# Four graph layers on one core: how the blocks of the program end on GpSimd

## What was changed

All eight places where the program opens a block (20 blocks when it runs) pass an option. With it GpSimd ends the block with a plain drain and the semaphores, as the other engines do, without the drain of its descriptor queue. All waits inside the blocks stay as they are.

```diff
@@ -196,7 +196,7 @@
                      "g1": "L3_gnn_W1", "g2": "L3_gnn_W2"}
-            block = tmp.enter_context(nc.Block())
+            block = tmp.enter_context(nc.Block(no_gpsimd_drain=True))
```

## What the kernel has to compute

```python
edge_index = jnp.stack([src, dst])
x = _layernorm(x + _L0_gnn_ref(x, edge_index, edge_weight, W_l, b_l, W_r))              # mean of neighbours, relu
x = _layernorm(x + _L1_gnn_ref(x, edge_index, edge_type_16, W1, root1, b1, W2, root2, b2))  # two relational convolutions
x = _layernorm(x + _L2_gnn_ref(x, edge_index, W, b))                                      # (x @ W + b)[col] summed by row
x = _layernorm(x + _L3_gnn_ref(x, edge_index, W1, b1, W2, att_src, att_dst, b2))          # GCN, then attention

# the core of each of them
msgs = x[src]
summed = jax.ops.segment_sum(msgs, dst, num_segments=N)
out = (summed / count) @ W_l.T + b_l + x @ W_r.T
```

## Baseline

| what | us |
|---|---|
| time, median of 3 runs (7166.1 to 7181.62) | 7168.15 |
| time of the profiled execution | 7157.06 |
| its span | 7155.3 |
| GpSimd busy | 4877.6 (68%) |
| VectorE busy | 4448.9 (62%) |
| TensorE matmul busy | 4402.2 (62%) |
| ScalarE busy | 2570.0 (36%) |

### Its profile

One profiled execution on the slowest core, in us unless ns is written; L12 is line 12 of the kernel. 1 busy time (PEld: TensorE's weight loads), 2 busy tenths in 40 slices (PEclk: granted clock), 3 DMA queues, 4 the chain that ended last, 5 costly groups with the idle time before them and its releaser, 6 DMA issues. The chain is left out here.

```text
span 7155.3 us, 101761 instructions
## 1 busy us (share of the span) xinstructions
PE 4402.2 (62%) x20442; PEld 3133.2 (44%) x20442; DVE 4448.9 (62%) x12047; ACT 2570.0 (36%) x6398; POOL 4877.6 (68%) x4987
## 2 busy tenths in 40 slices
PE   5655455298997988889999985000078800003998
PEld 1211111166776767767667764000067700002666
DVE  7755455676877875559867765554346644454776
ACT  0133222164665223332255554444323300033555
POOL 0377677266776877778777676776767677776664
PEclk9655555589999999999999997555589955556999
DMA  1000000056997548975499966997779833367998
GB/s 18 6 2 2 6 2 2 14 163 188 310 308 230 144 142 301 306 252 144 131 377 395 365 193 203 309 310 243 210 253 312 294 108 102 96 195 232 368 357 299
DMA packets 568721, 1411.93 MB, mean 197 GB/s; under 512 B 166037, under 2 KB 324434, under 8 KB 568642
## 3 DMA queue, kind: packets, MB, share of 16 engines
q0 software_dynamic: 215840, 524.84, 25.6%
q1 hardware_dynamic: 296066, 578.31, 24.0%
q10 hardware_dynamic: 56736, 308.03, 10.5%
HBM read 940.06 MB, written 470.69 MB: 197 GB/s over the span
## 5 line engine op out<-in xcount | busy, mean ns | idle before, releaser
L1089 POOL DMA_INDIRECT in_n<-seg_d,ends_d x1955 | 1902.9, 973 | 720.6 <-issue 583.4
L1133 ACT COPY xT_n<-ps_n 128x512 f32<-128x512 f32 x975 | 509.1, 594 | 1480.6 <-PE ps_n L1106 1480.6
L1146 ACT ACTIVATE u_n<-u_n,scale_n 128x256 f32<-128x256 f32 x1564 | 796.6, 595 | 1.9 <-ACT u_n L1146 1.9
L1119 PE MATMUL ps_n<-w_root,xT_n 128*128 128x256 f32 x3128 | 763.6, 395 | 51.9 <-DVE u_n L1228 51.9
L1119 PE MATMUL ps_n<-w_g,xT_n 128*128 128x256 f32 x3128 | 759.1, 393 | 57.2 <-DVE u_n L1209 56.7
L1119 PEld LDWEIGHTS ps_n<-w_root,xT_n 128*128 128x128 f32 x3128 | 585.8, 194 | 179.4 <-issue 93.2
L1119 PEld LDWEIGHTS ps_n<-w_g,xT_n 128*128 128x128 f32 x3128 | 582.2, 193 | 185.8 <-issue 101.1
L1228 DVE TENSOR_TENSOR u_n<-ps_n,in_n 128x512 f32<-128x512 f32 x588 | 403.0, 685 | 403.3 <-DMA in_n<-seg_d,ends_d 265.1
L977 PE MATMUL ps_e<-acc_e,carry_d 128*128 128x260 f32 x10 | 4.6, 546 | 1047.1 <-DVE acc_e L897 785.2
L610 POOL DMA_INDIRECT sorted_lo<-outrec_lo,to_lo x400 | 383.2, 958 | 322.7 <-ACT to_lo L548 288.6
L1106 PE MATMUL ps_n<-ident,in_n 128*128 128x128 f32 x3910 | 487.1, 275 | 126.5 <-DVE in_n L1189 62.6
(11 more groups left out here) (350 smaller groups left out, 9311.4 us busy)
## 6 DMA issues: line engine op xcount, KB each, us to landing
in_n<-x SPq DMA_DIRECT2D x195, 768.0 KB, 7.1
seg_d<-acc_e SPq DMA_DIRECT2D x800, 130.0 KB
in_n<-x SPq DMA_DIRECT2D x130, 780.0 KB, 9.5
x<-u_n ACTq DMA_DIRECT2D x130, 768.0 KB
y<-u_n ACTq DMA_DIRECT2D x130, 768.0 KB
in_n<-y SPq DMA_DIRECT2D x130, 768.0 KB, 7.5
x<-u_n ACTq DMA_DIRECT2D x65, 780.0 KB
in_n<-in_x_dram SPq DMA_DIRECT2D x65, 768.0 KB, 7.2
```

What stands on the lines that cost most here:

```text
L1089: pool.indirect_dma_start(out=inp[s][0][0:pp, q, :], out_offset=None, in_=ins[0][0][:, :], in_offset=bass.IndirectOffsetOnAxis(ap=o.ends[0 ...
L1119: last = pe.matmul(out_ps[0:pp, g, q * D:(q + 1) * D], xT[:, s % 2, g, z:z + pp], matrix[:, c, :], start=(bias is None and c == 0), stop=( ...
L1133: last = act.copy(xT[:, s % 2, g, 0:m * D], turn_ps[:, g, 0:m * D])
L1146: last = act.activation(u[s][0:pp, q, 0:D], u[s][0:pp, q, 0:D], ACT.Identity, bias=scale[0:pp, s, q, 1:2], scale=scale[0:pp, s, q, 0:1])
```

## On the chip

Faster: a run takes 0.87% less time than it did.

The changed kernel took 7109.39 us (median of 4 runs, 7104.06 to 7112.85) against 7169.05 us before (also four runs, one more than in the table above): a ratio of 0.9913, 95% interval 0.9896 to 0.993, or 59.7 us less.

What follows compares the result with a forecast made beforehand. The prediction took GpSimd's drains, where GpSimd arrives last at a block's end, to be on the path: 47.1 us at edge passes plus 13.4 us at sorts, so 7168.15 - 60.5 = 7107.6, say 7108 us, range 7092 to 7135.

Steps and rivals of the forecast that it cites:

- only block ends where GpSimd arrives last: All block ends: a shorter GpSimd drain saves time at six edge passes and two sorts; node passes and attention give nothing.
- The sum of 60.5 us for eight drains: Ends of edge passes and sorts: 47.1 us and 13.4 us removed from the path, together 60.5 us.
- the 47.1 predicted: Ends of the six edge passes: GpSimd drains of 7.888 us removed from the path, 6 x 7.85 = 47.1 us.
- the 13.4 predicted: Ends of the two sorts: GpSimd drains of 6.751 us removed from the path, 2 x 6.71 = 13.4 us.
- The price put on the drain that stays: Block ends after the change: a plain GpSimd drain costs 0.043 us, as where no DMA of GpSimd precedes.
- nothing would be given back beyond a microsecond or two: Stages after the block ends: same work, only earlier, gathers at the same pace; at most a microsecond or two lost.
- The strongest way to the other side: Edge-pass ends: 7.9 us is finishing after indirect DMAs, kept or paid by the next gather; 7168 us; 0.07 within 0.2%.

## Looking back

### Why the prediction was right

The main cause: in the kernel before, GpSimd ended the six edge passes and the two sorts last of all engines, with a drain of its descriptor queue of 7.888 and 6.75 us that began only after its last scatter had landed. The change removes these eight waits. With the drain left out of the six edge passes alone the kernel was 46.4 us faster, with it left out of the two sorts alone 12.5 us, and left out of the twelve other blocks it made no measurable difference (ratio 1.0, 0.9991 to 1.001). The two sum to 58.9 us, and the whole change measured 59.7 us.

Point by point:

- That only block ends where GpSimd arrives last would count, was right. The node passes' drains, up to 24.336 us each, were the longest in the trace and brought nothing: in the first node pass the drain began at 2237.0 while ScalarE and VectorE worked on to 2269.6 and 2273.0. With these and the other off-path drains removed alone the time stayed (7161.49 for 7160.39 us). Their length was mostly GpSimd's own last gathers: in the first node pass 11 of the 391 gathers began behind the start of the drain's record of 23.1 us, the last ended at 2251.7 and the drain at 2260.1, 8.4 us later.
- The sum of 60.5 us for eight drains came out at 59.7 us, and its terms show at the block ends: from the start of the last scatter to VectorE's closing semaphore it took 11.5 us at each edge pass before and 3.6 us after, 47.5 us over the six for the 47.1 predicted, and 9.3 and 2.5 us at each sort, 13.6 us over the two for the 13.4 predicted. The whole stages differ by less (over the traces with and without the drain, 42.8 us for the edge passes and 13.1 us for the sorts), because their bodies vary from one execution to another: the first edge pass needed 270.9 us to its last gather in the kernel before, 274.9 us in the changed one and 275.7 us in one with every edge pass drained. That the total came within 1 us of the sum is in part luck: the interval of the measured gain runs from 50 to 75 us.
- The price put on the drain that stays, 0.043 us, was taken from a block without DMAs of GpSimd. In the changed trace GpSimd shows no drain at all at these ends: branch at 6495.9, closing semaphore at 6496.1. The term was near zero either way.
- That nothing would be given back beyond a microsecond or two is not refuted, but the runs bound it only loosely. In the first pair of traces the node passes were 8.9 us longer in the changed kernel. With the drain left out of the edge passes alone they weren't longer (3238.9 us for 3242.1), so the earlier start shows no cost there. The fourth of them took 523.4 us in a kernel that kept all its edge and node drains and 514.7 us in one without any node drain, so its 514.2 and 525.6 us are a difference between executions. Whether leaving out the node passes' own drains costs a few us stays open: in sum they took 3238.9 to 3242.1 us in three traces with them and 3249.5 to 3251.6 us in three without, while the timed kernel without them and the other off-path drains was 1.1 us slower than the one before, with an interval from 6 us faster to 7 us slower.
- The strongest way to the other side, that the 7.9 us were finishing work after indirect DMAs that would stay or move to the next stage, didn't happen: the next gather started 2.49 us after the last scatter's end instead of 10.43 us, and itself took 0.97 us both times. Drained empty blocks put behind the edge passes of the changed kernel, where nothing else ran, brought the time back to 0.9993 of the old one. Something of the price does move where the next block still has a drain: with the sorts' drains alone left out, that of the block behind them took 4.795 us instead of 0.046, while another engine worked on for 76 us.

The Trainium skill, page "VectorE: DVE Perf Modes", section "The DRAIN you can't avoid", speaks of drains of about 12 ns on all five engines, from a kernel's preamble and postamble. The drains here stand at block ends inside the kernel. At the edge passes' ends those of SyncE (7 ns) and VectorE (10 to 24 ns) were near that figure, those of ScalarE (388 to 403 ns) and TensorE (755 to 2117 ns) weren't, and GpSimd's with a used descriptor queue took 7888 ns. The Trainium skill, page "DMA: Bandwidth & Descriptors", section "SWDGE vs HWDGE vs iDMA", says that descriptors of GpSimd's DMAs are written by software on GpSimd's own cores into rings, while those of SyncE and ScalarE are made by hardware. That fits a price that only GpSimd pays; what the drain does in these 7 to 8 us no run here shows.

### What to carry to other kernels

Look at the last instructions of each engine at a block's end, not at the busy table: the drain was in no busy time, and it was found by asking for the line that closes the block. In this kernel the drain of GpSimd's descriptor queue cost 6.75 to 7.9 us where GpSimd, having issued indirect DMAs, ended the block, and nothing that the times show where another engine ended it later, so count the block ends of the first kind and multiply. Here every edge and sort pass waits for the landing of GpSimd's DMAs by semaphores, and VectorE waits for the last gathers in the node passes; where a kernel has no such waits, the drain may be what orders its data, and this study says nothing on that case.

### What the runs showed of the hardware that was not expected

- The drain's price is nearly the same for very different histories: 6.75 us after 400 scatters of 16-byte rows, 7.888 us after some 200 indirect DMAs of wide rows, but 0.722 us after eight plain DMAs of one row, and 0.040 us directly behind another drain. What sets the step between 0.7 and 7 us stays open.
- More gathers since the last drain made it a little cheaper: 7.882 us after 202 indirect DMAs, 7.555 us after 593 and 7.228 us after 993, in one kernel, 0.327 us less at each step. Another kernel shows nearly the same steps (7.911, 7.560, 7.233 us), though there its first drain also had the sorts' 800 scatters before it. Why is open.
- Leaving out a drain can lengthen the next one. With the sorts' drains left out, the drain of the block behind them, in which GpSimd has no work, took 4.795 us where it had taken 0.046. There it was off the path; in a block that ends on GpSimd it wouldn't be.
- One and the same stage of 391 gathers took 514.2 us in one execution and 525.7 us in another, with GpSimd's mean gather at 968 and 997 ns, and other kernels of this study lie between and at both ends whether that stage has its drain or not. An 11 us difference in one stage between two single traces is thus no evidence of an effect of the change.
